# Experts' blocks: the high half turned by a transposing transfer, gate and up three blocks ahead of down

### What does this kernel compute?

```python
def _L1_ffn_ref(x, sg_w, su_w, sd_w, router_w, routing_bias, wg, wu, wd):
    H = 256; I = 512; E = 8; TOP_K = 2
    xt = x.reshape(-1, H)
    shared = silu(xt @ sg_w.T) * (xt @ su_w.T) @ sd_w.T
    probs = sigmoid(xt @ router_w.T + routing_bias)
    topk_p, topk_idx = top_k(probs, TOP_K)
    topk_p = topk_p / sum(topk_p, axis=-1, keepdims=True)
    w = zeros((T, E)).at[arange(T)[:, None], topk_idx].add(topk_p)
    g = einsum('th,eih->tei', xt, wg)
    u = einsum('th,eih->tei', xt, wu)
    h = silu(g) * u
    y = einsum('tei,ehi->teh', h, wd)
    routed = einsum('te,teh->th', w, y)
    return (shared + routed).reshape(orig_shape)
```

### What does the change do?

The high part of h is turned by a transposing transfer from SBUF to SBUF on SyncE's queue, and the low part by four transposes of TensorE, into two banks in turn. Four slots (HR) hold h's parts and their turned forms. Gate and up run LAG = 3 blocks ahead of down. SyncE issues the first three row blocks, and then a turned block and one or two row blocks in turn, up to eight ahead. The order of ScalarE and VectorE follows, and the HELD part's gate and up products are interleaved with the last three blocks.

```diff
--- before.py
+++ after.py
@@ -2102,6 +2102,8 @@
 NBLK = 2 * B * T // P + E_ - 1
 ROW = 272
 NR = 8
+HR = 4
+LAG = 3
 EW = 2 * 3 * NW
 
 
@@ -2158,8 +2160,8 @@
         xring = xw[:, 0:2].rearrange("p s j c -> p (s j c)")
         xb = xring[:, 0:NR * 2 * D].rearrange("p (n q t) -> p n q t", q=2 * NC, t=P)
         xtail = xring[:, NR * 2 * D:].bitcast(F32).rearrange("p (n t e) -> p n t e", t=2, e=E)
-        hT = xt[:, 1]
-        hb, lb = hh, hl
+        hT = xt[:, 0:2].rearrange("p s q (i t) -> p (s q) i t", t=P)
+        hb = [t[:].rearrange("p i t -> p (i t)")[:, n * 2 * FI:(n + 1) * 2 * FI] for t in (hh, hl) for n in range(2)]
         yb = wall[:, 0:8 * 4 * BT].bitcast(F32).rearrange("p (b k c) -> p b k c", k=2, c=BT)
 
         (rw_in, bias_in, w_hi, w_lo, rw_hi, rw_lo, consts, made) = (
@@ -2173,9 +2175,10 @@
         scattered = [sem(f"scattered{i}") for i in range(3)]
         (tail_ready, tab_ready, padded) = (sem(n) for n in ("tail_ready", "tab_ready", "padded"))
         row_in = [sem(f"row_in{i}") for i in range(NR)]
-        (bgu_done, bsg_ready, bh_ready, bhh_ready, bhl_ready, ht_done, ht_ready, bdn_done, y_ready, picked, id_ready) = (
-            sem(n) for n in ("bgu_done", "bsg_ready", "bh_ready", "bhh_ready", "bhl_ready", "ht_done", "ht_ready", "bdn_done",
-                             "y_ready", "picked", "id_ready"))
+        (bgu_done, bsg_ready, bh_ready, bhh_ready, bhl_ready, bdn_done, y_ready, picked, id_ready) = (
+            sem(n) for n in ("bgu_done", "bsg_ready", "bh_ready", "bhh_ready", "bhl_ready", "bdn_done", "y_ready", "picked", "id_ready"))
+        ht_in = [sem(f"ht_in{i}") for i in range(HR)]
+        lt_done, lt_ready = sem("lt_done"), sem("lt_ready")
         y_out = [sem(f"y_out{i}") for i in range(4)]
         (y0_in, y1_in, sum_ready, stored) = ([sem(f"y0_in{b}") for b in range(nb)], [sem(f"y1_in{b}") for b in range(nb)], sem("sum_ready"), sem("stored"))
 
@@ -2244,8 +2247,19 @@
                 sp.dma_start_transpose(xb[:, k % NR], xs[bass.ds(at, P), 0:D].bitcast(F16)).then_inc(row_in[k % NR], 16)
                 sp.dma_start(xtail[:, k % NR].rearrange("p t e -> p (t e)"), xs[bass.ds(at, P), D:ROW]).then_inc(row_in[k % NR], 16)
 
+            def turned_hidden(k):
+                sp.wait_ge(bhh_ready, k + 1)
+                if k >= HR:
+                    sp.wait_ge(bdn_done, k - HR + 1)
+                sp.dma_start_transpose(hT[:, k % HR, 0:NI], hb[k % HR][:, 0:FI]).then_inc(ht_in[k % HR], 16)
+
+            ahead = [min(NK, LAG + 2 * k, NR + k) for k in range(NK + 1)]
+            for k in range(LAG):
+                block_rows(k)
             for k in range(NK):
-                block_rows(k)
+                turned_hidden(k)
+                for n in range(ahead[k], ahead[k + 1]):
+                    block_rows(n)
 
             sp.wait_ge(bdn_done, NK)
             for i in range(4):
@@ -2344,7 +2358,9 @@
                 n = b * NI + i
                 act.wait_ge(h_ready, n + 1)
                 if b in HELD:
-                    act.wait_ge(ht_done, NK)
+                    for s in range(HR):
+                        act.wait_ge(ht_in[s], 16 * len(range(s, NK, HR)))
+                    act.wait_ge(lt_done, NK)
                 if b:
                     act.wait_ge(dn_done, 2 * b)
                 act.activation(hh[:, i, :], h[:, pair(n), :], ACT.Copy).then_inc(hh_ready, 1)
@@ -2373,22 +2389,22 @@
                 act.wait_ge(bh_ready, k + 1)
                 if k == 0:
                     act.wait_ge(dn_done, 2 * FIRST)
-                act.activation(hb[:, k % 2, :], h[:, k % 2, :], ACT.Copy).then_inc(bhh_ready, 1)
+                if k >= HR:
+                    act.wait_ge(ht_in[k % HR], 16 * (k // HR))
+                act.activation(hb[k % HR][:, 0:FI], h[:, k % 2, :], ACT.Copy).then_inc(bhh_ready, 1)
 
             def block_turned(k):
-                act.wait_ge(ht_done, k + 1)
-                if k >= 2:
-                    act.wait_ge(bdn_done, k - 1)
-                act.activation(hT[:, k % 2, :], half_bank(1), ACT.Copy).then_inc(ht_ready, 1)
-
-            block_squash(0)
-            block_high(0)
+                act.wait_ge(lt_done, k + 1)
+                if k >= HR:
+                    act.wait_ge(bdn_done, k - HR + 1)
+                act.activation(hT[:, k % HR, NI:2 * NI].rearrange("p i t -> p (i t)"), half_bank(k % 2)[:, 0:FI], ACT.Copy).then_inc(lt_ready, 1)
+
             for k in range(NK):
-                if k + 1 < NK:
-                    block_squash(k + 1)
-                block_turned(k)
-                if k + 1 < NK:
-                    block_high(k + 1)
+                block_squash(k)
+                block_high(k)
+                if k >= 1:
+                    block_turned(k - 1)
+            block_turned(NK - 1)
             for b in HELD:
                 for i in range(NI):
                     squash(b, i)
@@ -2556,7 +2572,9 @@
                 ve.wait_ge(picked, k + 1)
                 ve.tensor_scalar(idu[:, k % 8:k % 8 + 1], wid[:, k % 8, 1:2], spare[:, k:k + 1], None, ALU.add).then_inc(id_ready, 1)
                 ve.wait_ge(bhh_ready, k + 1)
-                ve.tensor_tensor(lb[:, k % 2, :], h[:, k % 2, :], hb[:, k % 2, :], ALU.subtract).then_inc(bhl_ready, 1)
+                if k >= HR:
+                    ve.wait_ge(lt_done, k - HR + 1)
+                ve.tensor_tensor(hb[k % HR][:, FI:2 * FI], h[:, k % 2, :], hb[k % HR][:, 0:FI], ALU.subtract).then_inc(bhl_ready, 1)
 
             def block_out(k):
                 ve.wait_ge(bdn_done, k + 1)
@@ -2564,18 +2582,21 @@
                     ve.wait_ge(y_out[k % 4], 16 * (k // 4))
                 ve.tensor_scalar(yt[:, k % 4, :], banks(r, DN + k % 2)[:, 0:D], wid[:, k % 8, 0:1], None, ALU.mult).then_inc(y_ready, 1)
 
+            early, late = HELD
             block_in(0)
-            block_in(1)
             block_hidden(0)
             for half in range(2):
                 update(FIRST - 1, half).then_inc(x_done, 1)
-            for k in range(NK):
-                if k + 2 < NK:
-                    block_in(k + 2)
-                if k + 1 < NK:
-                    block_hidden(k + 1)
-                if k:
-                    block_out(k - 1)
+            for k in range(1, LAG):
+                block_in(k)
+                block_hidden(k)
+            for k in range(NK - 1):
+                if k + LAG < NK:
+                    block_in(k + LAG)
+                    block_hidden(k + LAG)
+                else:
+                    hidden(early, k + LAG - NK)
+                block_out(k)
             block_out(NK - 1)
 
             def add(b, last=False):
@@ -2595,8 +2616,7 @@
                 for half in range(2):
                     update(b, half).then_inc(sum_ready, 1)
 
-            early, late = HELD
-            for i in range(NI):
+            for i in range(LAG - 1, NI):
                 hidden(early, i)
             add(0)
             hidden(late, 0)
@@ -2666,10 +2686,10 @@
                 pe.wait_ge(hl_ready, (b + 1) * NI)
                 if b == 0:
                     pe.wait_ge(w_lo, 3)
-                elif b == nb - 1:
-                    pe.wait_ge(ht_ready, NK)
                 elif b == FIRST:
                     pe.wait_ge(y_ready, NK)
+                elif b == nb - 1:
+                    pe.wait_ge(lt_ready, NK)
                 else:
                     pe.wait_ge(x_done, 2 * (b - 1) + half + 1)
                 for j in (2 * half, 2 * half + 1):
@@ -2708,44 +2728,45 @@
                     last = product(nc, banks(r, GU[k % 2][n]), [(x(p, c), w(n, q, c)) for c in range(NC) for p, q in ((0, 0), (1, 0), (0, 1))])
                 last.then_inc(bgu_done, 1)
 
-            def block_turn_hidden(k):
-                if k:
-                    pe.wait_ge(ht_ready, k)
-                for p, (src, ready) in enumerate(((hb, bhh_ready), (lb, bhl_ready))):
-                    pe.wait_ge(ready, k + 1)
-                    for i in range(NI):
-                        last = nc.tensor.transpose(half_bank(1)[:, (p * NI + i) * P:(p * NI + i + 1) * P], src[:, k % 2, i * P:(i + 1) * P], ident16[:])
-                last.then_inc(ht_done, 1)
+            def block_turn_low(k):
+                pe.wait_ge(bhl_ready, k + 1)
+                if k >= 2:
+                    pe.wait_ge(lt_ready, k - 1)
+                for i in range(NI):
+                    last = nc.tensor.transpose(half_bank(k % 2)[:, i * P:(i + 1) * P], hb[k % HR][:, FI + i * P:FI + (i + 1) * P], ident16[:])
+                last.then_inc(lt_done, 1)
 
             def block_down(k, at):
-                pe.wait_ge(ht_ready, k + 1)
+                pe.wait_ge(ht_in[k % HR], 16 * (k // HR + 1))
+                pe.wait_ge(lt_ready, k + 1)
                 if k >= 2:
                     pe.wait_ge(y_ready, k - 1)
                 else:
                     pe.wait_ge(x_done, 2 * FIRST - 1 + k)
```

(25 more changed lines are left out.)

### What does the profiler show before the change?

The page is one execution under the profiler, slowest core; times in us unless marked ns, Lnnn a source line. Parts: engine busy times, 40 slices in busy tenths (PEclk is TensorE's granted clock), DMA queues, the critical chain, the costliest instruction groups (busy, mean ns, idle before and its releaser), DMA issues. The chain is left out here.

```text
span 2121.9 us, 35485 instructions
## 1 busy us (share of the span) xinstructions
PE 1672.9 (79%) x12050; PEld 844.4 (40%) x12066; DVE 1297.3 (61%) x3528; ACT 1117.4 (53%) x1534; POOL 981.2 (46%) x987
## 2 busy tenths in 40 slices
PE   4888888888688887467777777477747778999997
PEld 2122222222245465123333333344424445666664
DVE  2767777777157897246666664444438884445445
ACT  2366766666446797245555554155526643444442
POOL 3144554541347630456777776255435871222222
PEclk9799999999889999668999987799977999999999
DMA  4432234330040000333333330322213442323216
GB/s 103 65 67 51 45 61 71 56 51 1 2 127 1 1 1 5 50 51 54 54 52 53 53 54 12 85 53 53 53 52 133 139 136 64 65 65 63 63 44 248
DMA packets 153058, 130.25 MB, mean 61 GB/s; under 512 B 69820, under 2 KB 137532, under 8 KB 152732
## 3 DMA queue, kind: packets, MB, share of 16 engines
q1 hardware_dynamic: 146404, 109.75, 25.9%
q0 software_dynamic: 6480, 18.23, 2.4%
HBM read 69.94 MB, written 47.55 MB: 55 GB/s over the span
## 5 line engine op out<-in xcount | busy, mean ns | idle before, releaser
L653 ACT ACTIVATE at_pexp<-ps 128x1024 f32<-128x1024 f32 (+3 forms) x480 | 385.6, 825 | 185.0 <-PE ps L890 183.7
L714 DVE TENSOR_REDUCE at_mx<-ps 128x1 f32<-128x512 f32 x512 | 324.3, 684 | 142.2 <-PE ps L897 140.1
L897 PE MATMUL ps<-at_ks,at_qs 48*128 48x512 f16 (+3 forms) x1024 | 286.0, 354 | 97.1 <-DVE at_mx L714 41.8
L890 PE MATMUL ps<-at_qs,at_ks 50*128 50x512 f16 (+4 forms) x1024 | 250.5, 342 | 21.1 <-DMA at_qs<-at_mhl 16.2
L950 PE MATMUL ps<-at_pexp,at_vaug 128*32 128x512 f32 (+4 forms) x2048 | 223.3, 529 | 11.2 <-issue 11.1
L161 PE MATMUL ps<-mo_wall,mo_xw 128*128 x852 | 197.5, 382 | 8.4 <-DMA mo_xw<-mo_xs 8.3
L2310 POOL DMA_INDIRECT mo_yd<-mo_xn,mo_idu x71 | 68.1, 959 | 259.0 <-DVE mo_xn L2565 250.7
L716 DVE CUSTOM_DVE_ANT_0 at_junk<-ps,at_lmask 128x192 bf16<-128x192 f32 x384 | 115.7, 353 | 80.9 <-PE ps L897 79.6
L897 PEld LDWEIGHTS ps<-at_ks,at_qs 48*128 48x128 f16 x1024 | 75.8, 97 | 209.5 <-DVE at_mx L714 122.4
L890 PEld LDWEIGHTS ps<-at_qs,at_ks 50*128 50x128 f16 x1024 | 70.1, 98 | 168.4 <-issue 95.0
L2370 ACT ACTIVATE mo_sg<-ps 128x512 f32<-128x512 f32 x71 | 42.4, 597 | 170.3 <-PE ps L161 170.3
(11 more groups left out here) (395 smaller groups left out, 3867.0 us busy)
## 6 DMA issues: line engine op xcount, KB each, us to landing
at_qs<-at_scratch SPq DMA_DIRECT2D x96, 128.0 KB, 7.1
at_ks<-at_scratch SPq DMA_DIRECT2D x96, 128.0 KB, 7.6
at_scratch<-at_qkh SPq DMA_DIRECT2D x64, 128.0 KB, 1.8
at_scratch<-at_qkl SPq DMA_DIRECT2D x64, 128.0 KB, 1.8
mo_wall<-mo_yd SPq DMA_DIRECT2D x16, 512.0 KB, 9.5
x_qs<-x_queries SPq DMA_DIRECT2D x48, 128.0 KB
mo_stage<-in_m_gate SPq DMA_DIRECT2D x9, 512.0 KB, 3.9
mo_stage<-in_m_up SPq DMA_DIRECT2D x9, 512.0 KB, 3.9
```

The lines of the kernel that those rows point to most:

```text
L653: last = act.activation(columns(pexp[:, U % 2, hh], at, n, stride, width), columns(banks(r, ST[S % 2], 2), at, n, stride, width), ACT.Exp, ...
L714: last = ve.reduce_max(out, score, AX.X)
L890: return nc.tensor.matmul(banks(r, ST[(b * K + k) % 2], 2)[:, piece.at:piece.at + piece.n], ks[rows, b % 2, h // 2, piece.idx * P:(piece.i ...
L897: return nc.tensor.matmul(banks(r, MX[i % 2])[:, piece.at:piece.at + piece.n], qs[rows, (n // 2) % 2, h // 2, piece.idx * P:(piece.idx + 1 ...
```

### What were the times without the change?

| | before |
|---|---|
| median of 3 runs | 2125.11 us (2122.58 to 2126.64) |
| the profiled execution: its time, its span | 2124.0 us, 2121.9 us |
| TensorE matmul busy over the span | 1672.9 us (79%) |
| VectorE, ScalarE, GpSimd busy | 61%, 53%, 46% |
| mean granted TensorE clock | 0.896 |

### What was expected?

TensorE was taken as the bound of the 71 expert blocks, at 4.35 us each. Removing 71 x 0.22 = 15.6 us, with start and end effects taken as zero, gave 2125.1 - 15.6 = 2109.5 us, range 2104 to 2120.

### What happened to the run time?

The edit hardly moved the run time (+0.29%).

The changed kernel took 2129.34 us (median of 20 runs, 2119.29 to 2138.28), the kernel before 2123.76 us beside it (20 runs, 2118.20 to 2130.61). The ratio is 1.0029, with an interval of 1.0015 to 1.0043: slower by 0.3%, where 15.6 us (0.7%) less were forecast.

A forecast was written before the change was run, and what follows sets the result against it.

The forecast's parts named there:

- What TensorE saves: In the 71 expert blocks, removing the four high-half transposes frees TensorE 0.22 us a block, 15.6 us in all.
- The load of the queue: SyncE's queue per block: 2.60 us plus 1.24 us for the added transfer, about 3.84 us, fits the 4.13 us period.
- The fill: At the start of the blocks, row 3 comes behind the first turned block: perhaps 1 us wait, netted to zero.
- The landing is hidden behind three blocks: The turned transfer's 2.7 us landing is hidden, since down comes three blocks after gate and up, about 12 us.
- The DMA engines: In the expert blocks, the DMA share should rise from 0.33 to about 0.5, which is no bound.
- The slower way that was named: SBUF transfer issues or lands at twice the row's cost; queue needs 5.08 us a block, about 2177 us; slower: chance 0.10.

### Why was the prediction wrong?

**The main cause.** The change took 0.22 us a block off TensorE and was forecast to save 15.6 us; it cost 5.6 us (2129.3 against 2123.8 us). SyncE's queue of transfer issues became the bound of the blocks. It serves two transposing transfers and a small one for each block, and over 54 blocks it needed 4.25 us a block, where TensorE needs 4.12 us; so it ran late, and turned blocks came too late for TensorE. With the small transfer of each block moved to GpSimd and one row block per turned block in the fill, and the transfers otherwise the same, TensorE kept 4.12 us throughout, the stretch from the first to the last turn of a block on TensorE fell from 304.1 to 287.1 us (before the change it was 303.2 us), and the kernel took 2106.9 us against 2125.9 us before.

**What TensorE saves: right.** The forecast took 0.22 us a block from the starts of the transposes, not from their printed durations. The period fell from 4.35 to 4.12 us, and in the kernel with both edits, called the relieved kernel below, the stretch was 16.1 us shorter than before. One down product of it had moved behind the last turn; counted to the end of the span it was 338.2 us against 353.0, so 14.8 us showed of the 15.6.

**The load of the queue: the step that failed.** The forecast added 2.60 us for a row block and 1.24 us for the turned block, got 3.84 us against a period of 4.13 us, and judged that it fits "with little to spare". Undisturbed, the round took 4.08 us, as a gap of 0.10 us ahead of the turned block's issue and 0.19 us more ahead of the row's came on top. More important, 13 of 114 transposing issues took over 1.3 us, up to 2.24 us, and the mean was 4.25 us. The sum had no term for this, and a margin of 0.04 us can't take it back. With one transposing transfer a block, before, 2 of 54 took over 1.3 us. In the relieved kernel slow issues of up to 2.29 us still occur, and 0.8 us of slack a block absorbs them.

**The fill: mis-sized.** About 1 us was allowed for it. The queue issued two row blocks behind each of the first turned blocks, which took 6.6 to 7.8 us a round against 4.12 us of TensorE, so it fell 16 us behind within six blocks. That cost TensorE 8.7 us in one profile and 8.4 us in another. At least 1.3 of the 8.7 us is the clock: behind a wait of 2.21 us the granted clock fell to 0.50, and the gate and up product of one block took 3.85 instead of 2.59 us. The forecast had no term for that. With one row block per turned block the first twelve periods took 48.4 instead of 57.3 us.

**The landing is hidden behind three blocks: true only for a transfer issued in time.** The three blocks, about 12 us, did cover it where the queue was on time. But the queue ran 5 to 8 us late from the tenth block to the sixty-fourth. A turned block with an ordinary landing was still in time; in two of the three waits of the fill the down product started 2.6 us after the issue. The later waits came where one was slow to land: four down products waited 0.2 to 1.1 us and started 3.7 to 4.5 us after the issue of their turned block, one at 1888.78 us after 4.42 us, a wait of 1.06 us. So slow issues kept the lead spent, and slow landings, which the lead would have hidden, reached TensorE. The landing was put at 2.7 us, the row's, without a spread.

**The DMA engines: right as to their share.** A share of about 0.5 was forecast as no bound. It was 0.45, and at 0.47 in the relieved kernel TensorE had no gap from 1900 to 1950 us.

**The slower way that was named.** It had the transfer out of SBUF issue at twice the row's cost. It issues at the same 1.21 us, and in two of the three waits of the fill the down product could start 2.6 us after it. The right queue was named for the wrong reason, with a price of 50 us that nothing showed.

**What is left.** The two profiles of the changed kernel put its stretch 0.9 and 3.4 us above that of before. One down product that stood ahead of the last turn now stands behind it, 1.3 us, so the stretch understates the cost. From the first turn to the end of the span they take 2.2 and 4.7 us more than before, against 5.6 us between the medians (interval of the ratio: 3 to 9 us). With all eight transposes left on TensorE and only the order changed, the time was 2.6 us above before, within its uncertainty, and from the first turn to the end 0.3 us. Whether the order costs anything more stays open. What makes an issue or a landing slow is open too. Slow issues came with the second transposing transfer of a block (13 of 114 against 2 of 54), so the DMA engines, or the queue's closer spacing, may have a part in them; no run separates the two.

### What carries over to other kernels?

The queue that issues transfers is an engine with a period of its own: add up its issues and the gaps between them, and compare the mean round, slow issues included, with the period of the engine that it feeds. A margin of 1% (0.04 us in 4.12) didn't win back a lead once it was spent; 0.8 us was enough here. A lead also hides slow landings, and not only the ordinary one. Here the clock fell to half during the stalls of the fill, so that a stall cost more than its wait. When a ring is filled beside urgent transfers, the fill should not take the place of those.

### What did the runs show of the hardware?

A transposing transfer of 128 x 512 float16 holds SyncE's queue for 1.21 us, whether its source is DRAM or SBUF, and a small transfer of 8 KB for 0.43 us; the row's landing was 2.7 us from its issue before, and 3.1 and 2.6 us in the two profiles with two a block. Two in 54 issues of a transposing transfer took over 1.3 us with one a block, and 13 in 114 with two. The Trainium skill says (DMA: Bandwidth & Descriptors, Issuing engines are not separate DMA queues) that initiating transfers on several engines saves only the sequencer's time to initiate them, which is usually small relative to the transfer. The runs fit the first half: with the small transfer issued by GpSimd the DMA share stayed about the same, 0.47 against 0.45. Here that time wasn't small: moving 0.6 us of it a block took the stretch from 304.1 to 289.8 us.

Moving the turned transfer to ScalarE's queue wasn't tried. The Trainium skill states (the same page, Silent corruption: two transposing streams in flight at once) that transposes of two issuing engines in flight together can corrupt each other; no run here shows it.

TensorE often lost 0.2 to 0.6 us more right after it had waited for a turned block, with nothing in the profile that it waited for: nine such gaps, 3.2 us in all, from 1780 to 2060 us. The cause wasn't looked for.
